# Six residual sub-layers in one program: first-batch work beside the layer norm, one block for a skipped path, earlier weight loads

## The chip, the cores and the metric

The kernel runs on 1 core of one Trainium2 chip. The metric is the device time of one execution in microseconds (us). All sizes below are fp32 unless another type is named.

## The reference

The program takes x [4, 128, 128] (4 batches, 128 tokens, width 128) and a context of [4, 2048, 128], and adds six sub-layers to x, each on the layer norm of x:

```python
x = x + L0_xattn(layernorm(x), ctx, ctx, fside, mask, wq,bq, wk,bk, wv,bv, wo,bo)
x = x + L0_attn (layernorm(x), Wq, Wk, Wv, Wg, bg, Wdl, Lparam, Wo, ln_g, ln_b)
x = x + L0_ffn  (layernorm(x), Wg, W1..W3, b1..b3, A1..A3, B1..B3)
x = x + L1_xattn(layernorm(x), ctx, Wq,bq, Wk,bk, Wv,bv)
x = x + L1_attn (layernorm(x), weight_qkv, out_w, out_b)
x = x + L1_ffn  (layernorm(x), gate_w, Wg, Wu, Wd)
```

- L0_xattn is a cross attention with 16 heads of width 8 over 2048 keys; a mask takes keys out, the softmax's result is multiplied by fside [4, 128, 2048], and an output projection follows. L1_xattn is the same without mask, fside and output projection.
- L0_attn ("retention") has 8 heads of width 128 with causal scores, decay and level weights, and a norm with gain and bias at its end.
- L0_ffn has 8 experts of hidden width 256 with low-rank additions, the top 2 for each token. L1_ffn has 8 experts that choose tokens.
- L1_attn is a self attention whose projection runs partly in fp16.

## The kernel before

There is no scheduler. The program is a row of `nc.Block()`s, written out by hand; in each block every engine has its own straight program, engines meet through semaphores, and at the end of a block all of them wait for one another. So an instruction starts once its engine reached it, its semaphores are there, and the blocks ahead are closed. SP issues every DMA, in order, on one queue.

The names and lines that matter:

- **Constants** (block at L101): SP loads x (L104), DVE fills small tiles (L109 to L115), POOL makes the identity `ident`, masks and selectors (L121 to L145).
- **layer_norm(load)** (L153, block at L157): SP issues the loads that it is given (`load`), DVE takes the statistics (`bn_stats` L167, `bn_aggr` L170, `var_eps` L172), POOL the power -0.5 (L181), DVE scales (L175), PE turns the result (L187), ACT copies it to `xT` (L193). Every sub-layer begins with it.
- **cross_attention(layer, w, masked)** (L502). `load` (L589 to L606) issues wq, wk, wv, bk, bq, bv (L594), the context's first two groups of 512 rows (L596) and, in layer 0, the mask's keys (L599), wo, bo (L601, L602) and two groups of fside (L604); the weights all count on one semaphore, `w_in`. It runs in the layer norm's block. The main block (L608) begins on PE with `pe.wait_ge(w_in, W_ALL)` and the query projection (L816), then for batch 0, group by group of 512 keys: turn the context rows (`turn`, L697), keys (`keys_step`, L709, stored as two fp16 halves by ACT L906 and DVE L1030, with their largest value L1033), values (`values_step`, L721), the turned fside (`sides_step`, L736), and once the split queries (`queries`, L749). The copy of the turned rows is ACT's in layer 0 (L899) and DVE's in layer 1 (L1022). SP stores the keys of half a batch to a DRAM scratch (`store_keys`, L620) and loads them back four heads at a time (`stack`, L635). Then come 128 units of scores (L784), exponentials on ACT (L942), the product with fside on DVE (L1073) and the sums with the values (L799, L808). The next batch's keys and values are made between the units.
- **Tail and choice**: a block at L1173 ends the last batch; DVE adds the result to x only if `safe` (a test of the range of the scores) is 1.
- **general_attention** (L197): the path for `safe` = 0, four blocks (L244, L340, L436, L466), after each cross attention. In each block every engine loads `safe` into a register and branches over its program (`unless_safe`). With these inputs all of them are skipped.
- **retention** (L1238): ten weight DMAs (`load`, L1263 to L1273) in the layer norm's block, all on `w_loaded`; a block at L1276 in which PE folds the weights (wk with wq L1285, the turned wo L1289, wz L1291, wo with wv L1294), ACT and DVE copy, and SP meanwhile issues the loads of the next sub-layer (`lora.load`, L1617 to L1632); then the block of the attention proper (L1343, first matmul L1347).
- **lora_ffn** (L1634) and **choice_ffn** (L1915) share `expert_sum` (L1497, block L1510). choice_ffn issues its four loads in its layer norm's block (L1932 to L1935), and its first matmul (L1943) waits for all four. **banded_attention** (L1784) loads three tiles likewise.

```python
for dst, src in ((wq[:], w["wq"]), (wk[:], w["wk"]), (wv[:], w["wv"]),
...
    sp.dma_start(dst, src).then_inc(w_in, 16)
```
```python
layer_norm(load)
with nc.Block() as block:
```
```python
pe.wait_ge(w_in, W_ALL)
for b in range(B):
    last = nc.tensor.matmul(bank[5][:, b * D:(b + 1) * D], xT[:, b * P:(b + 1) * P], wq[:],
                            start=True, stop=True)
last.then_inc(q_summed, 1)
```

## Time and profile before

| | |
|---|---|
| median of 3 runs | 742.68 us (741.46, 742.68, 743.99) |
| the profiled execution's own time | 743.97 us |
| its span in the trace | 742.3 us, so 1.7 us lie around it |
| busy: PE, DVE, ACT, POOL | 604.1, 365.4, 384.8, 12.8 us (81, 49, 52, 2% of the span) |
| TensorE's granted clock, mean | 0.917 |
| DMA | 62.48 MB, mean 84 GB/s |
| instructions | 18347 |

An execution is one profiled run on the core. Busy time is the union of an engine's instructions; waits, branches and DMA issues are not counted in it. "SPq" marks SP's queue, where a DMA issue has the length of its issuing. In a timeline a row with "x4" stands for four instructions that follow each other, its length is that of all of them, and the brackets behind it hold the engine's idle time before it and what ended it. "PEclk" is the clock that TensorE was granted, as a share of full speed.

### The profile page before, as it was taken

What the parts mean: (1) busy time and instruction counts of PE and PEld (TensorE: products, weight loads), DVE (VectorE), ACT (ScalarE), POOL (GpSimd) and SP (SyncE); (2) the same over time, 40 slices, a digit from 0 to 9 for tenths busy, and PEclk for the clock granted to TensorE, in tenths of its full rate; (3) what the DMA queues carried; (4) which work ended last, traced back from release to release, by engine and by line L of the source; (5) the groups of instructions that cost most, each with busy time, mean ns of one, the idle gap of its engine ahead of it and who ended that gap; (6) DMA issues with size and microseconds to landing.
All of it is one profiled execution on the core that took longest, in us unless ns stands there. A gap on an engine that the chain in (4) does not pass through costs nothing. (4 is left out here: it accounts for less than half of the span.)

```text
span 742.3 us, 18347 instructions
## 1 busy us (share of the span) xinstructions
PE 604.1 (81%) x7793; PEld 363.6 (49%) x7793; DVE 365.4 (49%) x615; ACT 384.8 (52%) x478; POOL 12.8 (2%) x30
## 2 busy tenths in 40 slices
PE   2859999999999963699399986499899999443697
PEld 1525545554554532367396654255455454222465
DVE  1548879988988961222451554323233321242144
ACT  1447876776778730444023222388787889321221
POOL 2000000000000000000100001000000000010000
PEclk9969999999999995899789996799999999865699
DMA  3593985786504006650000002865666522004100
GB/s 97 114 169 74 202 210 103 185 204 100 101 31 59 2 2 161 205 192 1 0 2 1 1 4 71 160 113 89 99 101 114 103 57 34 3 18 133 37 1 14
DMA packets 54677, 62.48 MB, mean 84 GB/s; under 512 B 10217, under 2 KB 36545, under 8 KB 53569
## 3 DMA queue, kind: packets, MB, share of 16 engines
q1 hardware_dynamic: 54592, 61.27, 39.0%
q8 instruction: 64, 1.05, 0.7%
q14 instruction: 21, 0.16, 0.1%
HBM read 50.50 MB, written 10.75 MB: 83 GB/s over the span
## 5 line engine op out<-in xcount | busy, mean ns | idle before, releaser
L1073 DVE TENSOR_TENSOR xa_g_ring<-xa_e_ring,xa_gpT 128x1024 f32<-128x1024 f32 x128 | 153.5, 1221 | 31.7 <-ACT xa_e_ring L942 28.5
L942 ACT ACTIVATE xa_e_ring<-banks,xa_neg 128x1024 f32<-128x1024 f32 x128 | 140.9, 1113 | 32.4 <-PE banks L784 31.8
L942 ACT ACTIVATE xa_e_ring<-banks 128x1024 f32<-128x1024 f32 x128 | 122.7, 1030 | 26.2 <-PE banks L784 26.2
L784 PE MATMUL banks<-xa_q_blocks,xa_kstack 64*128 64x256 f16 x1024 | 101.9, 279 | 2.9 <-ACT xa_e_ring L942 2.0
L808 PE MATMUL banks<-xa_e_ring,xa_v 128*9 128x128 f32 x2048 | 80.2, 275 | 0.3 <-issue 0.3
L808 PE MATMUL banks<-xa_g_ring,xa_v 128*8 128x128 f32 x2048 | 80.3, 275 | 0.0
L799 PE MATMUL banks<-xa_e_ring,den_ones 128*9 128x256 f32 x1024 | 80.2, 385 | 0.0
L808 PEld LDWEIGHTS banks<-xa_g_ring,xa_v 128*8 128x8 f32 x2048 | 56.4, 91 | 28.1 <-issue 0.8
L784 PEld LDWEIGHTS banks<-xa_q_blocks,xa_kstack 64*128 64x128 f16 x1024 | 30.2, 95 | 69.3 <-issue 39.4
L808 PEld LDWEIGHTS banks<-xa_e_ring,xa_v 128*9 128x9 f32 x2048 | 43.6, 90 | 27.5 <-issue 27.2
L1030 DVE SCALAR_TENSOR_TENSOR xa_k<-banks,xa_bk,xa_k 128x512 f16<-128x512 f32 x32 | 24.0, 751 | 57.3 <-ACT xa_k L906 57.0
L187 PE MATMUL banks<-ident,xn 128*128 128x128 f32 x24 | 7.5, 467 | 50.3 <-DVE xn L175 50.3
L709 PE MATMUL banks<-xa_ctxT,xa_wk 128*128 128x512 f32 x64 | 37.8, 674 | 7.3 <-DVE xa_ctxT L1022 4.9
L906 ACT ACTIVATE xa_k<-banks,xa_bk 128x512 f16<-128x512 f32 x32 | 22.1, 690 | 36.3 <-PE banks L709 36.3
L721 PE MATMUL banks<-xa_wv,xa_ctxT 128*128 128x128 f32 x256 | 37.6, 292 | 0.1
L193 ACT ACTIVATE xT<-banks 128x512 f32<-128x512 f32 x6 | 3.6, 597 | 64.8 <-PE banks L187 64.8
L721 PEld LDWEIGHTS banks<-xa_wv,xa_ctxT 128*128 128x128 f32 x256 | 32.6, 198 | 6.3 <-issue 3.3
L697 PE MATMUL banks<-ident,xa_ctx_rows 128*128 128x128 f32 x128 | 23.5, 311 | 14.8 <-DMA xa_ctx_rows<-in_ctx_dram 14.5
L187 PEld LDWEIGHTS banks<-ident,xn 128*128 128x128 f32 x24 | 4.4, 181 | 52.7 <-DVE xn L175 51.4
L799 PEld LDWEIGHTS banks<-xa_e_ring,den_ones 128*9 128x9 f32 x1024 | 15.6, 89 | 26.8 <-issue 26.6
L1022 DVE COPY xa_ctxT<-banks 128x512 f32<-128x512 f32 x16 | 11.0, 689 | 33.9 <-PE banks L697 33.9
L697 PEld LDWEIGHTS banks<-ident,xa_ctx_rows 128*128 128x128 f32 x128 | 16.1, 156 | 23.6 <-issue 23.5
(291 smaller groups left out, 746.4 us busy)
## 6 DMA issues: line engine op xcount, KB each, us to landing
xa_kstack<-k_scratch SPq DMA_DIRECT2D x128, 128.0 KB, 5.6
xa_ctx_rows<-in_ctx_dram SPq DMA_DIRECT2D x32, 256.0 KB, 5.5
k_scratch<-xa_k SPq DMA_DIRECT2D x32, 256.0 KB, 2.3
xa_gp<-in_fside_BxSxS_dram SPq DMA_DIRECT2D x16, 256.0 KB, 4.5
xa_mask_rows<-in_mask_BxSxS_ik_dram SPq DMA_DIRECT2D x4, 1024.0 KB
xa_next_rows<-in_mask_BxSxS_ik_dram SPq DMA_DIRECT2D x4, 896.0 KB
ret_lam_scratch<-ret_lam SPq DMA_DIRECT2D x4, 512.0 KB, 4.0
ret_lamw<-ret_lam_scratch SPq DMA_DIRECT2D x4, 512.0 KB, 5.0
```

The source lines that it names most:

```text
L187: last = nc.tensor.transpose(bank[0][:, b * P:(b + 1) * P], xn[:, b, :], ident[:])
L697: last = nc.tensor.transpose(rows_bank(m)[:, c * P:(c + 1) * P], ctx_rows[:, m % 2, c, :], ident[:])
L709: nc.tensor.matmul(keys_bank(b)[:], wk[:], ctxT[:], start=True, stop=True).then_inc(k_summed, 1)
L721: last = nc.tensor.matmul(bank[7][:, c * P:(c + 1) * P], ctxT[:, c * P:(c + 1) * P], wv[:], start=True, stop=True)
L784: last = nc.tensor.matmul(bank[2 * (u % AHEAD) + half][:, rr * 2 * P:(rr + 1) * 2 * P], cols(kstack[rows, b % 2, 2 * hf + rr, :], c, P), q ...
L799: nc.tensor.matmul(bank[6][32 * j:32 * j + DH + 1, 2 * hf * P:(2 * hf + 2) * P], den_ones[:], e_ring[:, k, :, :].rearrange("p (t r i) q -> ...
L808: last = nc.tensor.matmul(bank[6][32 * j:32 * j + VW, r * P:(r + 1) * P], v[:, b % 2, c, 4 * r + j, :], pv_in[:, k, 4 * (j // 2) + 2 * rr ...
L906: nc.scalar.activation(cols(k1, g, GK), keys_bank(b)[:], ACT.Identity, bias=bk[:]).then_inc(k1_out, 1)
L942: nc.scalar.activation(e_ring[:, k, :, :].rearrange("p (r c) t -> p r (c t)", r=2), banks[:, 2 * h:2 * h + 2, :], ACT.Exp, bias=cols(neg, ...
L1022: nc.vector.tensor_copy(ctxT[:], rows_bank(m)).then_inc(ctxT_out, 1)
L1030: nc.vector.scalar_tensor_tensor(out=cols(k2, g, GK), in0=keys_bank(b)[:], scalar=bk[:], in1=cols(k1, g, GK), op0=ALU.add, op1=ALU.subtrac ...
L1073: nc.vector.tensor_tensor(g_ring[:, k, :, :], e_ring[:, k, :, :], bcast(gpT[:, b % 2, c, :], 1, 8), ALU.mult).then_inc(weighted_out, 1)
```

## The change

- The block of constants is gone. POOL and DVE make them at the head of the first cross attention's main block (`make_identity`, `make_masks` on POOL; `make_fills`, `make_pairs` on DVE), and x is loaded there as the fourth DMA.
- In both cross attentions the layer norm has no block of its own: its steps stand in the main block, between the steps of batch 0. Rows, keys, values and sides of group 0 come first; the norm is turned into bank 4 after group 0's sides, the query projection follows the keys of group 1, the split queries the sides of group 1, `spread_queries` comes at group 2, and the mask's keys are turned into bank 0 at group 2.
- The loads stand in the order of use, and their semaphores are split: rows 0, wk and bk on `ctx_in[0]`; wv, bv and rows 1 on `ctx_in[1]`; the rest on `w_in`.
- The general path's four blocks become one. It is still one branch on each engine; the last part, the clearing of the semaphores, waits for the sums.
- Loads are issued earlier: retention's ten at the end of the first cross attention's SP program, the second cross attention's eight in the layer norm's block of lora_ffn, and the banded attention's three and choice_ffn's four at the end of the second cross attention's SP program. The tiles are allocated outside the sub-layers for this (`RetentionWeights`, `CrossWeights`, `BandWeights`, `ChoiceWeights`), and `q_abs`, `q_bound` share memory with `num`.
- Nothing is changed in the 128 units of either attention, in the tails, in retention's own steps, in the experts or in the banded attention's steps.

```diff
-        with nc.Block() as block:
-            @block.sync
-            def _(sp):
-                sp.dma_start(x[:], A["x"].rearrange("b t d -> t b d")).then_inc(x_moved, 16)
...
-                layer_norm(load)
+                norm = LayerNorm()
                 with nc.Block() as block:
                     @block.sync
...
+            def load(self, sp):
+                w = self.w
+                rows_dram = A["ctx_1024"].rearrange("b (g c p) d -> (b g) p c d", p=P, c=CPG)
+                sp.dma_start(self.ctx_rows[:, 0, :, :], rows_dram[0]).then_inc(ctx_in[0], 16)
+                sp.dma_start(self.wk[:], w["wk"]).then_inc(ctx_in[0], 16)
+                sp.dma_start(self.bk[:], w["bk"].rearrange("(d a) -> d a", a=1)).then_inc(ctx_in[0], 16)
+                if self.masked:
+                    sp.dma_start(x[:], A["x"].rearrange("b t d -> t b d")).then_inc(x_moved, 16)
+                sp.dma_start(self.wv[:], w["wv"]).then_inc(ctx_in[1], 16)
+                sp.dma_start(self.bv[:], w["bv"].partition_broadcast(P)).then_inc(ctx_in[1], 16)
+                sp.dma_start(self.ctx_rows[:, 1, :, :], rows_dram[1]).then_inc(ctx_in[1], 16)
...
+                sp.dma_start(self.wq[:], w["wq"]).then_inc(w_in, 16)
+                sp.dma_start(self.bq[:], w["bq"].partition_broadcast(P)).then_inc(w_in, 16)
...
+                        if masked:
+                            weights.load(sp)
                         load_rows(2)
...
+                        load_next(sp)
...
-                        pe.wait_ge(w_in, W_ALL)
-                        for b in range(B):
-                            last = nc.tensor.matmul(bank[5][:, b * D:(b + 1) * D], xT[:, b * P:(b + 1) * P], wq[:],
-                                                    start=True, stop=True)
-                        last.then_inc(q_summed, 1)
+                        def project_queries():
+                            pe.wait_ge(w_in, W_ALL)
+                            pe.wait_ge(xT_ready, norm.k + 1)
...
                         turn(0)
                         for g in range(GPB):
                             keys_step(0, g)
...
+                            if g == 1:
+                                project_queries()
                             if masked and g == 2:
...
+                                turn_keep()
                             if g + 1 < GPB:
                                 turn(g + 1)
                             values_step(0, g)
                             sides_step(0, g)
                             if g == 0:
+                                norm.turn(pe, bank[4])
+                            if g == 1:
                                 queries(0)
                         turn(GPB)
...
-                        dve.wait_ge(w_in, W_ALL)
-                        dve.wait_ge(q_summed, layer + 1)
...
+                        norm.stats(dve)
+                        if masked:
+                            make_pairs(dve)
+                        else:
                             rows_copy(0)
                         for g in range(GPB):
                             keys_step(0, g)
+                            if g == 0:
+                                norm.scale(dve)
+                            if g == 1:
+                                scale_queries()
...
-                layer_norm(load)
+                layer_norm(lambda sp: None)
...
+                    cross_attention(0, cross0, True, ret.load)
...
+                lora_ffn("ffn0", lora, cross1.load)
...
+                def load_last(sp):
+                    band.load(sp)
+                    choice.load(sp)
+
+                cross_attention(1, cross1, False, load_last)
```

The order of the instructions at three places (a row is an instruction, or several like it; written tile, `<-`, tiles read). First PE at the start of the program; L187 (before) and L176 (now) turn the norm, L816 and L848 are the query projection, L697 and L727 turn context rows, L709 and L739 make keys. Before:

```order
L183 UNCONDITIONAL_BRANCH
L187 MATMUL banks<-ident,xn 128x128 x4
L157 UNCONDITIONAL_BRANCH
L676 UNCONDITIONAL_BRANCH
L816 MATMUL banks<-xa_wq,xT 128x128 x4
L697 MATMUL banks<-ident,xa_ctx_rows 128x128 x4
L709 MATMUL banks<-xa_ctxT,xa_wk 128x512
L697 MATMUL banks<-ident,xa_ctx_rows 128x128 x4
L721 MATMUL banks<-xa_wv,xa_ctxT 128x128 x4
L736 MATMUL banks<-ident,xa_gp 128x128 x4
L749 MATMUL banks<-ident,xa_q_live 128x128 x4
L709 MATMUL banks<-xa_ctxT,xa_wk 128x512
```

Now:

```order
L706 UNCONDITIONAL_BRANCH
L727 MATMUL banks<-ident,xa_ctx_rows 128x128 x4
L739 MATMUL banks<-xa_ctxT,xa_wk 128x512
L727 MATMUL banks<-ident,xa_ctx_rows 128x128 x4
L751 MATMUL banks<-xa_wv,xa_ctxT 128x128 x4
L766 MATMUL banks<-ident,xa_gp 128x128 x4
L176 MATMUL banks<-ident,xn 128x128 x4
L739 MATMUL banks<-xa_ctxT,xa_wk 128x512
L848 MATMUL banks<-xa_wq,xT 128x128 x4
L727 MATMUL banks<-ident,xa_ctx_rows 128x128 x4
```

The turned norm and the query projection moved from ahead of the first rows to behind the first and the second group of keys, and between them no block ends.

Second, SP at the start of the program; L104, L594 and L596 (before) are L521 to L534 now. Before:

```order
L104 DMA x<-in_x_dram 128x4x128
L101 UNCONDITIONAL_BRANCH
L158 UNCONDITIONAL_BRANCH
L594 DMA xa_wq<-in_L_xattn_wq_k_dram 128x128
L594 DMA xa_wk<-in_L_xattn_wk_k_dram 128x128
L594 DMA xa_wv<-in_L_xattn_wv_k_dram 128x128
L594 DMA xa_bk<-in_L_xattn_wk_b_dram 128x1
L594 DMA xa_bq<-in_L_xattn_wq_b_dram 128x128
L594 DMA xa_bv<-in_L_xattn_wv_b_dram 128x128
L596 DMA xa_ctx_rows<-in_ctx_dram 128x4x128 x2
```

Now:

```order
L521 DMA xa_ctx_rows<-in_ctx_dram 128x4x128
L522 DMA xa_wk<-in_L_xattn_wk_k_dram 128x128
L523 DMA xa_bk<-in_L_xattn_wk_b_dram 128x1
L525 DMA x<-in_x_dram 128x4x128
L526 DMA xa_wv<-in_L_xattn_wv_k_dram 128x128
L527 DMA xa_bv<-in_L_xattn_wv_b_dram 128x128
L528 DMA xa_ctx_rows<-in_ctx_dram 128x4x128
L531 DMA xa_gp<-in_fside_BxSxS_0_dram 128x512 x2
L533 DMA xa_wq<-in_L_xattn_wq_k_dram 128x128
```

The first context rows moved from the seventh place to the first, and x from the first to the fourth.

Third, DVE at the start of the second cross attention (the norm's L167 to L175 are L156 to L170 now; L1022 and L1068 copy turned rows, L1030 and L1076 store keys). Before:

```order
L167 BN_STATS bn<-x 128x6 x4
L170 BN_AGGR mv<-bn 128x2 x4
L172 TENSOR_SCALAR var_eps<-mv 128x4
L175 TENSOR_SCALAR xn<-x,mv,rstd 128x128 x4
L157 UNCONDITIONAL_BRANCH
L985 UNCONDITIONAL_BRANCH
L1116 TENSOR_TENSOR xa_q_rows<-banks,xa_bq 128x512
L1119 TENSOR_SCALAR xa_q_rows<-xa_q_rows 128x512
L1013 COPY xa_q_live<-xa_q_rows 128x512
L1022 COPY xa_ctxT<-banks 128x512
L1030 SCALAR_TENSOR_TENSOR xa_k<-banks,xa_bk,xa_k 128x512
```

Now:

```order
L156 BN_STATS bn<-x 128x6 x4
L159 BN_AGGR mv<-bn 128x2 x4
L161 TENSOR_SCALAR var_eps<-mv 128x4
L1068 COPY xa_ctxT<-banks 128x512
L1076 SCALAR_TENSOR_TENSOR xa_k<-banks,xa_bk,xa_k 128x512
L1079 TENSOR_REDUCE xa_kmax<-xa_k 128x1
L170 TENSOR_SCALAR xn<-x,mv,rstd 128x128 x4
L1068 COPY xa_ctxT<-banks 128x512
```

The scaling of the norm and the three steps of the queries left the place ahead of the first copy of rows; the scaling now stands between the first keys and the second copy.

## Rows read from the trace of the kernel before

**Rows 1.** Windows by stage, core 0; columns as in the first row of the answer.
```profile
0.00:45.87 45.87, 20.60 (x95) 14.91 (x96) 14.48 (x40) 11.22 (x17) 4.49 (x19) 0.93 0.56 119
45.87:276.21 230.34, 219.52 (x3850) 117.44 (x3849) 197.12 (x211) 166.96 (x179) 0.00 (x0) 0.98 0.52 109
...
443.53:478.73 35.20, 16.77 (x77) 12.07 (x78) 15.71 (x34) 6.56 (x9) 2.01 (x2) 0.72 0.54 112
```

**Rows 2.** Timeline of the first 46 us: start, length, engine, line, operation, [idle before <-releaser].
```profile
0.81 0.44 SPq L104 DMA_DIRECT2D x<-in_x_dram  x1
...
16.02 2.08 PE L816 MATMUL banks<-xa_wq,xT 128*128 128x128 f32 x8 [6.09 <-DMA xa_bo<-in_L_xattn_wo_b_dram]
...
17.88 1.06 PE L697 MATMUL banks<-ident,xa_ctx_rows 128*128 128x128 f32 x4
...
28.77 0.81 SPq L620 DMA_DIRECT2D k_scratch<-xa_k  x2
...
44.85 1.09 PE L697 MATMUL banks<-ident,xa_ctx_rows 128*128 128x128 f32 x4 [7.20 <-DMA xa_ctx_rows<-in_ctx_dram]
45.87 0.61 PE L784 MATMUL banks<-xa_q_blocks,xa_kstack 64*128 64x256 f16 x4
```

**Rows 3.** DMA issues, 0 to 60 us: KB each, median us from issue to landing.
```profile
xa_ctx_rows<-in_ctx_dram SPq DMA_DIRECT2D x7, 256.0 KB, 5.5
...
x<-in_x_dram SPq DMA_DIRECT2D x1, 256.0 KB, 2.9
...
xa_bk<-in_L_xattn_wk_b_dram SPq DMA_DIRECT2D x1, 0.5 KB, 2.1
```

**Rows 4.** Waits of DVE over the whole run: us in total, times, longest us.
```profile
DVE bn L167 <- PEq L466: 11.7, 2, 6.0
...
DVE bn L167 <- PEq L1510: 0.3, 1, 0.3
```

**Rows 5.** Timeline, 281 to 304 us: retention's layer norm and weight folds.
```profile
281.98 0.87 DVE L167 BATCH_NORM_STATS2 bn<-x 128x6 f32<-128x128 f32 x4 [5.77 <-PEq L466]
...
286.28 0.60 ACT L193 ACTIVATE xT<-banks 128x512 f32<-128x512 f32 x1 [13.09 <-PE banks L187]
...
288.85 0.29 SPq L1617 DMA_DIRECT2D ffn_wg<-in_L_ffn_Wg_dram  x1
...
292.12 3.53 PE L1285 MATMUL banks<-ret_wk,ret_wq 128*128 128x128 f32 x16 [5.87 <-DMA ret_ln_b<-in_L_attn_ln_b_dram]
...
300.08 1.08 ACT L1306 ACTIVATE ret_wvo<-banks 128x512 f32<-128x512 f32 x2 [3.31 <-PE banks L1294]
301.81 1.53 SPq L1632 DMA_DIRECT2D ffn_b_down<-in_L_ffn_b_dram  x1
...
303.90 0.94 PE L1347 MATMUL banks<-ret_wzT,xT 128*128 128x104 f32 x3 [3.85 <-PEq L1276]
```

**Rows 6.** Timeline, 443 to 479 us: start of the second cross attention.
```profile
443.85 0.87 DVE L167 BATCH_NORM_STATS2 bn<-x 128x6 f32<-128x128 f32 x4 [0.32 <-PEq L1510]
...
445.17 0.17 DVE L172 TENSOR_SCALAR var_eps<-mv 128x4 f32<-128x4 f32 x1
...
446.46 1.12 DVE L175 TENSOR_SCALAR xn<-x,mv,rstd 128x128 f32<-128x128 f32 x4 [1.12 <-POOL rstd L181]
...
454.75 0.68 DVE L1022 COPY xa_ctxT<-banks 128x512 f32<-128x512 f32 x1
...
463.35 0.81 SPq L620 DMA_DIRECT2D k_scratch<-xa_k  x2
...
478.73 0.61 PE L784 MATMUL banks<-xa_q_blocks,xa_kstack 64*128 64x256 f16 x4
```

**Rows 7.** Timeline, 681 to 692 us: start of the last feed-forward.
```profile
681.48 0.60 ACT L193 ACTIVATE xT<-banks 128x512 f32<-128x512 f32 x1 [7.96 <-PE banks L187]
...
690.04 1.87 PE L1943 MATMUL banks<-ffn_gate_w,xT 128*128 128x8 f32 x8 [8.60 <-DMA ffn_wd<-in_L_ffn_Wd_dram]
```

**Rows 8.** Window from the last transposes ahead of the first scores on.
```profile
44.85:52.50 7.65, 7.14 (x65) 3.17 (x69) 4.63 (x4) 5.83 (x6) 0.00 (x0) 0.50 0.85 200
```

599 lines of the change are left out of this document (328 added, 271 removed).

## The prediction

> **What bounds the kernel now.** I read the windows by stage first [rows 1], to see what share of a stage is matmul time. From 45.87 to 276.21 us, the units of the first cross attention, PE is busy 219.52 of 230.34 us at a clock of 0.98: a change that touches nothing there wins nothing there. The first 45.87 us hold only 20.60 us of PE, the 35.20 us at the start of the second cross attention 16.77. So the time to be had lies in the starts of stages, where I went from the windows to the timeline, and asked of each start which wait ends last.
>
> *First start.* PE's first real work waits for weights: the query projection at 16.02 us, behind 6.09 us of idle that the last of the weights (bo) ended, and only behind it the first context rows at 17.88 [rows 2]. From these rows a chain runs: keys of two groups stored at 28.77, scratch, stack, and the first scores at 45.87 [rows 2]. Nothing before 17.88 is needed by this chain but rows, wk and the identity.
>
> *General path.* DVE waits 11.7 us in two waits (6.0 at most) at the norm behind the last general block, while behind a plain block it waits 0.3 [rows 4].
>
> *Retention.* xT is begun at 286.28, the weight folds begin at 292.12, after 5.87 us that the last of ten weight loads ended, and are over with ACT's copies at 300.08 + 1.08. But the block ends later: SP issues the next loads from 288.85 to 301.81 + 1.53 = 303.34, and the first matmul of the next block, at 303.90, waited for the block, not for the folds [rows 5].
>
> *Second cross attention.* The norm's statistics are done at 445.17 + 0.17 = 445.34, the first copy of turned rows comes at 454.75, the first key store at 463.35, the first scores at 478.73 [rows 6].
>
> *Last feed-forward.* xT is there at 682.08, the gating matmul starts at 690.04, after 8.60 us idle ended by the load of wd [rows 7].
>
> **The change part by part**, against the profiled execution (743.97 us).
>
> *A, first start.* SP's first issue is at 0.81 and one takes 0.44 [rows 2]. Rows 0, wk and bk go out first: bk at about 0.81 + 0.49 + 0.44 = 1.74, and lands 2.1 later at 3.8 [rows 3]; rows 0, 256 KB like x, take x's 2.9 and land at 3.7. I say 4.1 for the first transposes. From the first transposes to the key store it took 28.77 - 17.88 = 10.89 us [rows 2]. The new order swaps the split queries (four transposes) for the norm's (four transposes) in group 0, and puts the query projection, eight matmuls in 2.08 us at this pace [rows 2], ahead of later turns only. So about 4.1 + 10.9 = 15.0, and I add 1.0, because rows 1 now leave behind x, wv and bv and may land as late as the 5.5 of [rows 3] behind an issue at 3.5, against a second turn wanted about 3.7 after the first: 16.0. From the store to the first scores it took 45.87 - 28.77 = 17.10, which goes through scratch and stack, and through the fifth group of context rows, whose transposes stand ahead of the scores [rows 2]; these transfers keep their order, so 17.1 stay: scores at 33.1, **12.8 us** earlier. Bounds: 13.8 without the added 1.0; 10.8 if rows 1 or the slow clock cost 3. Half speed is already in these terms: the 1.06 us of the first transposes at 17.88 is that of the ones at 44.85 (1.09) [rows 2], in a window with a clock of 0.50 [rows 8]. x leaves fourth, at about 2.2, lands at 5.1; from the statistics to the scaling it takes 446.46 - 443.85 = 2.6, so with the 1.1 of the scaling the norm is ready at about 9, while PE turns it only behind group 0's keys, values and sides, some two thirds into the 10.9, at about 11: these steps cover it. Were x 3 us later, the cover would be gone, and each us more would cost one. The constants block is in the 12.8 already (its close is ahead of the first row); POOL's identity is needed at 4.1 and is its first work.
>
> *B, general path.* Two times four blocks are skipped in 11.7 us; less two plain ends of 0.3 that is 11.1 for eight, 1.39 each. Six go: **8.0 us** on the path, since all engines stand at these blocks. Bounds: 6.0 if a larger body is dearer to branch over, 8.8 if the ones that go are the dear ones.
>
> *C, retention.* Its loads now end during the units. The folds could begin at 286.88 + 0.3 instead of 292.12, 4.9 earlier, and the chain of folds would be over at 301.16 - 4.9 = 296.3. But SP's issues, in one queue with 1.5 to 3.5 us for the large ones, set the block's end. Before, they started at 288.85, after the ten loads; now right after the norm's block, at 287.2: **1.7 us**. Of the earlier start more may come if those issues were slow because the ten loads filled the queue ahead of them; then the folds' end counts, and the gain is 303.34 - 296.3 = 7.1 at most. At least 1.2, were the issues up to 0.5 slower. I take 1.7, as the row of the last block's wait names the block and not the folds.
>
> *D, the second cross attention's eight loads* go into a norm's block of about 5 us, the banded attention's three beside them to the end of SP's program in the units. Hidden: 0. Their cover is the 4.9 us of the norm (281.98 to 286.88 in [rows 5]); eight issues of 0.44 are 3.5, and if the block ended with them none of it would show.
>
> *E, second cross attention.* With rows and weights there, the first copy of rows needs only the statistics, in front of it on DVE: 445.4 instead of 454.75. Copy to store took 463.35 - 454.75 = 8.60, and the scaling of the norm, 1.12, now stands between the first keys and the next copy: 9.8. Store at 455.2, **8.1 us** earlier; store to first scores 15.38 as before, through the same transfers. Bounds: 10.4 if PE does not fall to half speed here, 6 if the query work that moved between groups 1 and 2 delays the store.
>
> *G, last feed-forward.* Gating starts 0.3 behind xT, at 682.4 instead of 690.04: **7.6 us**, with little to argue: the load was the only other wait.
>
> Sum: 12.8 + 8.0 + 1.7 + 8.1 + 7.6 = 38.2, so 743.97 - 38.2 = 705.8 for an execution like the profiled one. The median of the runs shown is 1.3 below it, so **704.5 us**. By the bounds, 31.6 (10.8 + 6.0 + 1.2 + 6.0 + 7.6) to 47.7 (13.8 + 8.8 + 7.1 + 10.4 + 7.6), which gives 695.0 to 711.1 against the median.
>
> **A rule against the trace.** PE works at a clock of 0.98 in the units and at 0.50 right behind the wait for rows [rows 1, 8], so idle at a start is paid again in slow work behind it: 7.65 us of window, PE busy for 7.14 of them, at half speed. The Trainium skill, TensorE: Matmul & The Clock Gate, in its part on thin-M matmuls, says that waits for DMA let the clock fall and that work kept together keeps it up. The trace agrees. My sum takes the starts' later halves with their old durations, so the clock is a rival.
>
> **The rivals.**
>
> *Clock.* Shorter gaps (8.60 us at the gating, 5.87 at the folds) could keep TensorE at full speed behind them. At most half of the work in such windows is won: 7.14 / 2 = 3.6 us behind one start, and two or three starts of this kind have less PE work; I give 4 more us than the sum: about 700. Against it, the waits ahead of the first scores (7.20 us in [rows 2]) stay in both attentions.
>
> *The folds, not SP, end retention's block.* Then C is 7.1 and the time 704.5 - 5.4 = 699. For it: the issues from 295 to 303 are long, which a full queue makes; against it: they carry the most bytes and would be long alone.
>
> *The larger skipped body.* If a branch over one body of four costs more than one over a quarter, B falls: at 3.4 us for each of the two that stay (2.0 more than 1.39) the time is 708.5. For it: eight skips cost 1.39 each where a plain end costs 0.3 [rows 4], so the skip itself costs a good us. The Trainium skill, Runtime: NRT & Kernel Launch, section on instruction fetch, holds that a branch whose target lies outside the fetched window makes the engine wait for a fetch; no row here parts that from the register load.
>
> *The head start is not kept.* The query path now begins at group 1; if scores wait for `q_blocks` and not for the stack, A and E shrink by 2 to 3 each: about 709. Against it: in the old run the queries were spread long before the stack was in.
>
> *Slower.* TensorE at half speed in the units. PE's 219.52 us there, if the throttle granted half, would cost one us for each us of it: from 38 us at half speed on, the gain is gone, and at 45 the time is about 750. It would come if the stage ran into its units without the work that raised the clock. Against it: the old run entered them at 0.50 too and still has 0.98 over the stage [rows 1, 8].
>
> **How the numbers follow.** Forecast as summed 0.60, clock 0.14, folds 0.08, larger body 0.09, head start lost 0.07, slower by the clock in the units 0.01, and 0.01 for no change, if several losses met. About 0.3% (2.2 us) is what a measurement of this kernel can tell from no change. All cases but the last two are faster by far more: faster 0.98, same 0.01, slower 0.01. The forecast's own bounds reach from 695 to 711; the rivals lie within or near them. Range 696 to 712.
>
> **What would show it right or wrong.** In the new trace: first scores at about 33 us, with the first key store at 16; DVE's wait behind each general path at about 1.7 us instead of 5.9; the folds' first matmul right after the norm's block while that block still ends with SP's last issue; between the statistics and the first scores of the second cross attention 33.4 - 8.1 = 25.3 us; the gating matmul within 0.5 us of xT. The units of the first attention must keep their 230 us. Wrong would be: a first start over 36 us, a general path over 3 us, or units that grew.

## The result and the profile after

The changed kernel takes 713.58 us (median of 6 runs, 709.03 to 715.45). The kernel before, run beside it, takes 745.6 (6 runs, 741.46 to 750.52). The ratio is 0.9556, with a 95% interval of 0.9503 to 0.9608. The profiled execution took 709.49 us, its span is 707.8, against 742.3 before: 34.5 us less, where 38.2 were forecast.

From the page of the changed kernel, the rows of PE's busy time, of its granted clock and of the DMA share in 40 slices:

```profile
PE 605.5 (86%) x7793; PEld 363.3 (51%) x7793; DVE 364.9 (52%) x615; ACT 384.9 (54%) x478; POOL 12.8 (2%) x30
...
PEclk9889999999999996899879999899999999966799
DMA  5966983984519003640000001965665619100000
```

PE is as busy as before (605.5 against 604.1 us), in a shorter span. So all of the gain is idle time of PE.

**The stages.** Each is read from the timeline, between the same events in both kernels: first scores of an attention (start), x written (end), first statistics of a norm (start), first matmul of retention's second block, first gating matmul.

| stage | before | after | gain | forecast |
|---|---|---|---|---|
| A: start to first scores | 45.87 | 32.45 | 13.4 | 12.8 |
| units and tail of the first attention | 230.34 | 233.68 | -3.3 | 0 |
| B: both general paths | 5.77 + 5.95 | 1.99 + 2.23 | 7.5 | 8.0 |
| C: retention's norm and folds | 21.91 | 19.70 | 2.2 | 1.7 |
| retention proper and first feed-forward | 139.95 | 141.29 | -1.3 | 0 |
| E: second attention to its first scores | 34.88 | 25.22 | 9.7 | 8.1 |
| units and tail of the second | 164.35 | 164.21 | 0.1 | 0 |
| banded attention | 28.15 | 28.45 | -0.3 | 0 |
| G: last norm to gating | 12.86 | 5.20 | 7.7 | 7.6 |
| last feed-forward from gating | 52.26 | 53.37 | -1.1 | 0 |
| sum | 742.3 | 707.8 | 34.5 | 38.2 |

The windows of four of these stages, columns as in [rows 1]:

```profile
0.00:32.45 32.45, 18.65 (x94) 13.54 (x95) 14.14 (x40) 11.11 (x17) 4.49 (x19) 0.96 0.79 168
32.45:266.13 233.68, 220.94 (x3850) 117.80 (x3849) 197.12 (x211) 166.97 (x179) 0.00 (x0) 0.98 0.57 118
...
287.83:429.12 141.29, 125.42 (x703) 92.20 (x704) 53.52 (x134) 43.70 (x75) 2.15 (x3) 0.92 0.13 45
429.12:454.34 25.22, 13.62 (x76) 9.58 (x78) 15.42 (x34) 6.56 (x9) 1.97 (x2) 0.98 0.63 125
```

The first attention's units hold 220.94 us of PE where they held 219.52 [rows 1], in 233.68 us instead of 230.34. The second attention's start has a clock of 0.98, where it had 0.72. The clock of the first row is no measure: it reads full speed until 29.8 us, but in the timeline the first keys' two matmuls take 2.07 us (at 6.78) and the next two 1.10 (at 13.05), so the first of them ran at half.

The start of the program, in the changed kernel's timeline, answers to [rows 2]:

```profile
0.81 0.44 SPq L521 DMA_DIRECT2D xa_ctx_rows<-in_ctx_dram  x1
...
5.01 1.09 PE L727 MATMUL banks<-ident,xa_ctx_rows 128*128 128x128 f32 x4 [5.01 <-DMA xa_bk<-in_L_xattn_wk_b_dram]
...
15.68 0.81 SPq L641 DMA_DIRECT2D k_scratch<-xa_k  x2
...
31.43 1.09 PE L727 MATMUL banks<-ident,xa_ctx_rows 128*128 128x128 f32 x4 [5.28 <-DMA xa_ctx_rows<-in_ctx_dram]
...
32.45 1.46 PE L814 MATMUL banks<-xa_q_blocks,xa_kstack 64*128 64x256 f16 x12
```

The first context rows are turned at 5.01 us (4.1 forecast), the first keys stored at 15.68 (16.0), and the first scores stand at 32.45 (33.1). They still wait for the fifth group's rows, as before. So the three parts of A were not met one by one: the start came 0.9 later, since bk left at 1.84 and landed 3.0 us later, not 2.1, and the way to the store took 10.7 us where 11.9 were summed, since the 1.0 added for rows 1 was not needed.

DVE's wait behind the general paths, the row that answers to [rows 4], and retention's start, which answers to [rows 5]:

```profile
DVE bn L156 <- PEq L282: 4.2, 2, 2.2
```

```profile
268.13 1.09 DVE L156 BATCH_NORM_STATS2 bn<-x 128x6 f32<-128x128 f32 x4 [1.99 <-PEq L282]
...
273.59 3.75 PE L1354 MATMUL banks<-ret_wk,ret_wq 128*128 128x128 f32 x16 [0.94 <-PEq L186]
...
282.65 1.09 ACT L1375 ACTIVATE ret_wvo<-banks 128x512 f32<-128x512 f32 x2 [4.18 <-PE banks L1363]
...
286.68 0.61 SPq L1701 DMA_DIRECT2D ffn_b_down<-in_L_ffn_b_dram  x1
...
287.83 0.51 PE L1416 MATMUL banks<-ret_wzT,xT 128*128 128x104 f32 x1 [5.21 <-PEq L1345]
```

The folds start at 273.59, right behind the norm's block, and ACT's copies are over at 283.74. But the next block's matmul starts at 287.83, behind SP's last issue (286.68 + 0.61), as forecast. SP's row of issues takes 13.7 us (273.55 to 287.29), where it took 14.5 before (288.85 to 303.34).

The second cross attention, which answers to [rows 6], and the gating matmul, which answers to [rows 7]:

```profile
429.12 0.87 DVE L156 BATCH_NORM_STATS2 bn<-x 128x6 f32<-128x128 f32 x4 [0.32 <-PEq L1579]
429.12 0.63 PE L727 MATMUL banks<-ident,xa_ctx_rows 128*128 128x128 f32 x4 [1.49 <-PEq L1579]
...
430.51 0.68 DVE L1068 COPY xa_ctxT<-banks 128x512 f32<-128x512 f32 x1
...
431.25 1.12 PE L739 MATMUL banks<-xa_ctxT,xa_wk 128*128 128x512 f32 x2 [1.51 <-DVE xa_ctxT L1068]
...
438.82 0.81 SPq L641 DMA_DIRECT2D k_scratch<-xa_k  x2
...
453.32 1.08 PE L727 MATMUL banks<-ident,xa_ctx_rows 128*128 128x128 f32 x4 [5.58 <-DMA xa_ctx_rows<-in_ctx_dram]
...
454.34 1.46 PE L814 MATMUL banks<-xa_q_blocks,xa_kstack 64*128 64x256 f16 x12
```

```profile
653.52 0.60 ACT L181 ACTIVATE xT<-banks 128x512 f32<-128x512 f32 x1 [7.95 <-PE banks L176]
...
654.43 1.85 PE L2034 MATMUL banks<-ffn_gate_w,xT 128*128 128x8 f32 x8 [0.94 <-PEq L186]
```

### The profile page after: what moved, and what is told of

It is laid out like the page before. It is cut to its first block and busy times, and to the rows that moved or that the text cites. A ratio compares the mean times of both kernels' runs of the same rounds, so it can differ in the third digit from the quotient of the medians.

```text
span 707.8 us, 18187 instructions
## 1 busy us (share of the span) xinstructions
PE 605.5 (86%) x7793; PEld 363.3 (51%) x7793; DVE 364.9 (52%) x615; ACT 384.9 (54%) x478; POOL 12.8 (2%) x30
## 3 DMA queue, kind: packets, MB, share of 16 engines
q8 instruction: 64, 1.05, 0.7%
## 5 line engine op out<-in xcount | busy, mean ns | idle before, releaser
L838 PEld LDWEIGHTS banks<-xa_e_ring,xa_v 128*9 128x9 f32 x2048 | 43.8, 90 | 29.8 <-issue 29.4
L1076 DVE SCALAR_TENSOR_TENSOR xa_k<-banks,xa_bk,xa_k 128x512 f16<-128x512 f32 x32 | 24.0, 750 | 56.4 <-ACT xa_k L950 56.2
L739 PE MATMUL banks<-xa_ctxT,xa_wk 128*128 128x512 f32 x64 | 37.1, 661 | 5.0 <-DVE xa_ctxT L1068 3.5
L727 PE MATMUL banks<-ident,xa_ctx_rows 128*128 128x128 f32 x128 | 22.4, 302 | 17.4 <-DMA xa_ctx_rows<-in_ctx_dram 10.9
L176 PE MATMUL banks<-ident,xn 128*128 128x128 f32 x24 | 7.0, 431 | 30.9 <-DVE xn L170 30.9
L727 PEld LDWEIGHTS banks<-ident,xa_ctx_rows 128*128 128x128 f32 x128 | 14.9, 150 | 25.1 <-issue 23.7
L1068 DVE COPY xa_ctxT<-banks 128x512 f32<-128x512 f32 x16 | 11.0, 689 | 31.5 <-PE banks L727 31.5
L1625 ACT ACTIVATE ffn_act<-banks 128x512 f32<-128x512 f32 x16 | 9.6, 597 | 32.2 <-PE banks L1588 32.2
```

The lines of the kernel that those rows point to most:

```text
L727: last = nc.tensor.transpose(rows_bank(m)[:, c * P:(c + 1) * P], ctx_rows[:, m % 2, c, :], ident[:])
L739: nc.tensor.matmul(keys_bank(b)[:], wk[:], ctxT[:], start=True, stop=True).then_inc(k_summed, 1)
L838: last = nc.tensor.matmul(bank[6][32 * j:32 * j + VW, r * P:(r + 1) * P], v[:, b % 2, c, 4 * r + j, :], pv_in[:, k, 4 * (j // 2) + 2 * rr ...
L1076: nc.vector.scalar_tensor_tensor(out=cols(k2, g, GK), in0=keys_bank(b)[:], scalar=bk[:], in1=cols(k1, g, GK), op0=ALU.add, op1=ALU.subtrac ...
```

## The experiments

Each kernel is the changed kernel but for the edit shown. "Pause" below is explained at the first experiment. The stages of all runs, from their own profiles, and what their times gave:

| run | A | units 1 | general, both | C | ret. + ffn | E | units 2 | G | span | median | ratio to before, 95% |
|---|---|---|---|---|---|---|---|---|---|---|---|
| changed kernel | 32.45 | 233.68 | 4.2 | 19.70 | 141.29 | 25.22 | 164.21 | 5.20 | 707.8 | 713.58 | 0.9556 (0.9503 to 0.9608) |
| e1 | 33.40 | 232.55 | 4.2 | 19.74 | 141.27 | 25.48 | 164.50 | 5.20 | 707.9 | 710.76 | 0.9541 (0.9499 to 0.9584) |
| e2 | 32.13 | 232.05 | 4.3 | 19.91 | 139.97 | 26.71 | 164.58 | 5.20 | 705.0 | 707.72 | 0.9492 (0.9451 to 0.9534) |
| e3 | 32.51 | 231.39 | 4.3 | 22.69 | 142.87 | 25.95 | 165.19 | 5.20 | 710.9 | 712.75 | 0.9550 (0.9504 to 0.9596) |
| e4 | 31.37 | 234.84 | 4.2 | 20.73 | 140.11 | 26.02 | 163.63 | 5.19 | 707.2 | 709.65 | 0.9517 (0.9478 to 0.9555) |
| e5 | 34.17 | 234.25 | 11.5 | 19.17 | 139.95 | 25.81 | 164.99 | 5.20 | 715.2 | 718.98 | 0.9634 (0.9560 to 0.9709) |
| e6 | 32.25 | 235.53 | 3.9 | 19.62 | 141.14 | 30.11 | 162.94 | 5.19 | 712.4 | 714.92 | 0.9585 (0.9523 to 0.9648) |
| e7 | 32.00 | 232.93 | 4.2 | 20.28 | 142.94 | 29.72 | 164.55 | 5.20 | 712.9 | 715.18 | 0.9575 (0.9508 to 0.9642) |
| e8 | 36.24 | 233.04 | 4.2 | 20.14 | 140.95 | 25.45 | 163.66 | 5.20 | 710.7 | 717.33 | 0.9615 (0.9551 to 0.9679) |
| e9 | 31.73 | 232.98 | 4.2 | 15.05 | 139.05 | 26.44 | 161.86 | 5.20 | 698.0 | 705.39 | 0.9438 (0.9398 to 0.9478) |
| e10 | 31.17 | 229.40 | 4.2 | 15.51 | 139.16 | 26.03 | 162.58 | 5.20 | 694.8 | 703.49 | 0.9431 (0.9396 to 0.9466) |
| e11 | 33.10 | 237.53 | 4.2 | 19.60 | 139.94 | 26.74 | 163.15 | 13.06 | 717.4 | 720.35 | 0.9637 (0.9585 to 0.9689) |
| e12 | 32.42 | 231.31 | 4.2 | 19.62 | 140.75 | 25.67 | 165.85 | 5.20 | 705.4 | 706.87 | 0.9479 (0.9445 to 0.9513) |

Intervals of neighbours overlap, so a verdict on one stage is taken from the profile of that stage, not from the medians. There is one profile for each kernel, and stages vary with the same instructions in them: A from 31.2 to 34.2 us (all but e8), C from 19.2 to 20.7 (without e3, e9, e10), E from 25.2 to 26.7 (without e6, e7), the second units from 161.9 to 165.9. G (without e11) and the waits at the general path (without e5) vary by less than 0.1, but for the second wait in e6, 1.88 instead of 2.23. Where only a stage's length is compared, a difference within such a spread shows nothing.

### e1: the changed kernel again

The 3.3 us that the first attention's units had grown by lay mostly in one place. PE's rows of the changed kernel's timeline, around unit 106:

```profile
222.34 0.62 PE L829 MATMUL banks<-xa_e_ring,den_ones 128*9 128x256 f32 x8
222.78 0.60 PE L838 MATMUL banks<-xa_g_ring,xa_v 128*8 128x128 f32 x10
225.22 0.40 PE L838 MATMUL banks<-xa_g_ring,xa_v 128*8 128x128 f32 x6 [1.84 <-issue]
```

Line 838 is a run of sixteen equal matmuls that wait for nothing between them. After ten of them PE stands for 1.84 us, and the row names no releaser ("issue"). That is the pause. The DMA queues of the same kernel from 210.5 to 222.5 us, to 0.9 us before it:

```profile
## 3 DMA queue, kind: packets, MB, share of 16 engines
q1 hardware_dynamic: 2519, 1.99, 102.0%
```

No packet of an instruction queue is among them, while the 16 engines were full (102%) with the last stack of keys and, right behind it, retention's 2 MB of weights. Over the whole run the page has 64 packets, 1.05 MB, in queue q8 and 0.16 MB in q14; PE has 15,586 of the 18,187 instructions, so I take q8's packets of 16 KB for PE's pages. The trace does not say whose they are. By this reading PE got no new page for 12 us.

> The changed kernel as it is, a second profile and more times. Stall theory (a page of PE's instructions comes late because the retention weights fill the DMA queues behind the last stack of keys): the units of the first cross attention again hold one pause of PE in the middle of a run of equal matmuls of 1 to 3 us, while those loads are under way, and the stage from first scores to x takes 232 to 234 us. Chance theory (the pause of 2.2 us was a single event of that execution): no such pause, and the stage takes 230 to 231 us as before the change.

The pause came again, at the same matmuls, with 2.0 us of idle; the stage took 232.55. Chance is out. The median of this second set of six, 710.76, lies 2.8 us under the first set's.

### e2: the loads behind the last stacks let go one by one

```diff
+                        def pace(i):
+                            sp.wait_ge(scores_out, U0 + (B - 1) * NU + 8 + 4 * min(i, 5))
...
+                    pace(i)
                     sp.dma_start(dst[:], src.rearrange("(h s) d -> s h d", h=HA)).then_inc(loaded, 16)
```

> The loads issued behind the last stack of each cross attention (retention's; the banded attention's and the last feed-forward's) are let go one by one, every four units, so that no burst of 2 MB or more forms. Stall theory: no pause of PE inside a run of equal matmuls in the last 24 units, first attention 2 us shorter than in the changed kernel, second about 1 us shorter, 2 to 4 us less in all. Chance theory: no difference over 1 us. Another: the loads end too late and the retention's folds wait, 1 us or more longer at its start.

The pause in the first attention is gone. Windows of the changed kernel:

```profile
217.00:222.70 5.70, 5.70 (x124) 2.91 (x124) 5.25 (x5) 4.71 (x6) 0.00 (x0) 1.00 1.15 209
222.70:225.30 2.60, 0.76 (x21) 0.37 (x12) 2.10 (x2) 0.87 (x1) 0.00 (x0) 1.00 1.12 316
```

and of this one:

```profile
217.00:222.70 5.70, 5.70 (x125) 2.89 (x124) 4.99 (x5) 4.73 (x5) 0.00 (x0) 1.00 0.56 103
222.70:225.30 2.60, 2.60 (x60) 1.32 (x63) 2.48 (x3) 2.23 (x2) 0.00 (x0) 1.00 0.24 72
```

In the 2.6 us of the second window PE works for 0.76 us in the first kernel and for all of them in the second. A page of instructions came within the last stack's transfers (211 to 220 us), with no weights behind them:

```profile
## 3 DMA queue, kind: packets, MB, share of 16 engines
q1 hardware_dynamic: 612, 0.99, 87.0%
q8 instruction: 1, 0.02, 1.3%
```

In the second attention a pause of 1.66 us remained, at 590.2, though its loads were let go one by one as well, so it is not their burst that makes one there: the last stack is under way. The stage was not shorter (164.58), so that half of the expectation failed. The first attention was 1.6 us shorter than in the changed kernel and only 0.5 us shorter than in e1, since in this execution units 64 to 68 took 9.01 us, where they took 7.66 and 7.84.

### e3: retention's loads back in its norm's block

```diff
-                layer_norm(lambda sp: None)
+                layer_norm(weights.load)
...
-                    cross_attention(0, cross0, True, ret.load)
+                    cross_attention(0, cross0, True, lambda sp: None)
```

> Retention's ten loads go back into its layer norm's block, all else as changed. SP-bound theory (the fold block ends with SP's last issue): this costs only the ten issues' time ahead of the next loads, 1.7 us at the stage's start, and the units win the 2.2 us of the pause back, so that the whole is the same within 1 us. Fold-bound theory: the stage's start is 5 us longer, and the whole 3 to 5 us.

No pause in the first attention, which took 231.39. Retention's start took 22.69 us, 3.0 more, between the two expectations. The folds began 5.7 us later (11.21 us behind the statistics instead of 5.47), yet the block lost only 3.0, since it ended with SP's last issue:

```profile
285.58 1.08 ACT L1375 ACTIVATE ret_wvo<-banks 128x512 f32<-128x512 f32 x2 [3.53 <-PE banks L1363]
287.62 0.47 SPq L1701 DMA_DIRECT2D ffn_b_down<-in_L_ffn_b_dram  x1
...
288.62 2.00 PE L1416 MATMUL banks<-ret_wzT,xT 128*128 128x104 f32 x8 [3.08 <-PEq L1345]
```

ACT's copies end at 286.66, SP's issue at 288.09, the next block starts at 288.62. So SP's issues end this block too, and they took 14.0 us with the ten loads ahead of them: those loads did not make them long. Behind the block retention's own part, up to the next norm's statistics, took 63.55 us instead of 61.83, since TensorE was at half its clock for 10.2 us from 288.1 on, for 6.8 from 285.8 on in the changed kernel. The median ratio is the changed kernel's: this move, the one that C priced, wins nothing in the whole.

### e4: retention's large loads issued twice

```diff
+                self.load(sp)
+                sp.wait_ge(self.loaded, 160)
+                for dst, src in ((self.wq, self.w["wq"]), (self.wk, self.w["wk"]), (self.wv, self.w["wv"])):
+                    sp.dma_start(dst[:], src.rearrange("(h s) d -> s h d", h=HA)).then_inc(self.loaded, 16)
+                sp.dma_start(self.wo[:], self.w["wo"]).then_inc(self.loaded, 16)
...
-                        pe.wait_ge(w_loaded, 160)
+                        pe.wait_ge(w_loaded, 224)
```

> The four large retention loads (2 MB) are issued once more, into the same tiles, as soon as the first ten have landed; nothing else is changed, the folds wait for both. Stall theory: one or two more pauses of PE of 1 to 3 us inside runs of equal matmuls, near the second burst, so the first attention is 1 to 5 us longer than in the changed kernel. Chance theory: nothing longer, since the second burst lies wholly beside the units.

One pause (1.73 us), at the first burst, as before; none at the second, whose loads SP issued from 228.98 to 232.93. The stage is 1.2 us longer than in the changed kernel, but by other groups of units (24 to 32 took 16.41). The theory as I had put it ("a burst of 2 MB makes a pause") was wrong in this point. What differs is what lies ahead of the burst: the first is issued right behind the last stack, the second when nothing else is under way.

### e5: four blocks again in the general path

The function `general_attention` is that of the kernel before.

> The general path has its four blocks again, all else as changed. Each skipped block costs the same (theory of the forecast): the two waits of DVE behind the general path grow from 2.0 and 2.2 us to 5.8 and 5.9, 7.5 us in all, and the kernel is 7 to 8 us longer. Larger-body theory: the one block that stays was dearer than a quarter, so the first of four costs less than now and the total grows by over 8 us.

```profile
DVE bn L156 <- PEq L480: 11.5, 2, 5.8
```

11.5 us in two waits, against 4.2: 7.3 for six blocks, 1.2 each. The one that stays, and holds the bodies of all four, costs 2.0 and 2.2, less 0.3 for a plain end 1.7 and 1.9: somewhat dearer than 1.2, by half a microsecond, not by two. This execution showed a second price of the pause. The clock row falls behind it:

```profile
223.50:226.80 3.30, 1.33 (x28) 0.51 (x20) 1.89 (x2) 0.76 (x2) 0.00 (x0) 0.99 1.10 326
226.80:230.20 3.40, 3.40 (x48) 1.56 (x44) 1.32 (x2) 2.13 (x2) 0.00 (x0) 0.50 0.27 61
230.20:233.00 2.80, 2.80 (x68) 1.38 (x60) 2.09 (x2) 1.91 (x2) 0.00 (x0) 1.00 0.01 3
```

After the pause TensorE had half its clock (0.50) for 3.4 us, and the four units 104 to 108 took 9.16 us instead of 5.24. The same was seen in e6 (9.09) and e11 (9.19), not in e1, whose pause was as long (2.00) and whose four units took 7.62.

### e6: a block of its own for the second attention's norm

```diff
-                norm = LayerNorm()
+                norm = LayerNorm() if masked else layer_norm(lambda sp: None)
```

with the norm's steps in the main block for layer 0 alone.

> The second cross attention has its layer norm in a block of its own again, ahead of its main block, but its loads stay early and the steps' order of batch 0 stays. Forecast's view: the first copy of rows waits for the whole norm and a close of a block, about 4.5 us instead of none, and 1.1 of it is given back since the scaling leaves the chain of the keys: start to first scores 28.5 to 29.5 instead of 25.2 to 25.5. Rival: what brought the gain was the clock and the loads, so it is under 27.

```profile
435.74 1.09 PE L728 MATMUL banks<-ident,xa_ctx_rows 128*128 128x128 f32 x4 [0.94 <-PEq L186]
```

30.11 us, a little over the expected 28.5 to 29.5: the norm beside batch 0 is worth 4.9 of E's 9.7, or 3.4 against the longest E of the kernels that share it (26.7). A part of this is the clock: TensorE was at half in the first turns (1.09 us for four, 0.63 in the changed kernel).

### e7: the second attention's loads at the head of its block

```diff
-                        if masked:
-                            weights.load(sp)
+                        weights.load(sp)
...
-                lora_ffn("ffn0", lora, cross1.load)
+                lora_ffn("ffn0", lora, lambda sp: None)
```

> The second cross attention's eight loads are issued at the head of its own block (in the changed kernel's order, rows first), all else as changed. Rows, wk and bk would then land 4.1 us after the block's start as in the first attention, where they landed 4.2 after the first issue, so 4 us are lost in front of the first turn, and 1.5 to 2 more if TensorE falls to half speed in that gap: start to first scores 29 to 31.5 us. If the early loads count for little: under 27.

29.72 us: the early loads are worth 4.5 of E (3.0 against the longest), the lower clock included. TensorE's pace is halved as well, the keys' row has 2.08 where the changed kernel has 1.12:

```profile
430.15 0.87 DVE L156 BATCH_NORM_STATS2 bn<-x 128x6 f32<-128x128 f32 x4 [0.32 <-PEq L1578]
...
433.55 1.12 PE L726 MATMUL banks<-ident,xa_ctx_rows 128*128 128x128 f32 x4 [4.88 <-DMA xa_bk<-in_L_xattn_bk_dram]
...
435.45 2.08 PE L738 MATMUL banks<-xa_ctxT,xa_wk 128*128 128x512 f32 x2 [0.78 <-DVE xa_ctxT L1067]
```

### e8: the old order of loads at the start

```diff
-                sp.dma_start(self.ctx_rows[:, 0, :, :], rows_dram[0]).then_inc(ctx_in[0], 16)
...
                 if self.masked:
                     sp.dma_start(x[:], A["x"].rearrange("b t d -> t b d")).then_inc(x_moved, 16)
+                sp.dma_start(self.wq[:], w["wq"]).then_inc(w_in, 16)
...
+                sp.dma_start(self.ctx_rows[:, 0, :, :], rows_dram[0]).then_inc(ctx_in[0], 16)
```

> At the start of the program the loads are issued in the order of the kernel before (x, wq, wk, wv, bk, bq, bv, rows 0, rows 1, mask, wo, bo, sides), in the one block with its split semaphores. Order theory: rows 0 leave eighth, 3.3 us later, and land about 5 us after they are issued, at 9.5 to 10 us instead of 4.9, so the first scores come 4 to 5 us later (36.5 to 38). Block theory (the gain at the start comes from taking weights, norm and constants off the path, not from the order): under 1.5 us later.

```profile
4.22 0.43 SPq L529 DMA_DIRECT2D xa_ctx_rows<-in_ctx_dram  x1
...
9.45 1.09 PE L726 MATMUL banks<-ident,xa_ctx_rows 128*128 128x128 f32 x4 [9.45 <-DMA xa_ctx_rows<-in_ctx_dram]
```

First scores at 36.24, 3.8 later than in the changed kernel, just short of the expected 36.5 and later than in each of the twelve other kernels with the new order (31.2 to 34.2): of A's 13.4 us the order of the loads is 3.8, or 2 to 5 by that spread. The rest should come from taking the norm, the query weights and the block of constants off the path; no run takes these apart.

### e9: the feed-forward's loads issued a block later

```diff
-                        load_next(sp)
...
                             sp.dma_start(lamw[:, b, :, :], skewed).then_inc(lamw_ready, 16)
+                        load_next(sp)
```

> The loads of the first feed-forward are no longer issued in retention's fold block but by SP in the next block, behind the gather of the level weights. SP-bound theory: the fold block then ends with ACT's last copy (283.7 in the changed kernel, against SP's last issue at 287.3), so the stage's start is 3.6 us shorter, 16 to 16.5 instead of 19.7, and the whole 3 to 4 us. Rival: the block's end waits for something else, nothing gained; or the feed-forward waits for its weights and gives it back (its norm block to the next one over 80 us).

```profile
275.71 1.09 PE L1354 MATMUL banks<-ident,ret_wo 128*128 128x128 f32 x8
...
280.35 1.09 ACT L1371 ACTIVATE ret_wvo<-banks 128x512 f32<-128x512 f32 x2 [3.32 <-PE banks L1359]
...
281.75 1.11 PE L1412 MATMUL banks<-ret_wzT,xT 128*128 128x104 f32 x8 [1.43 <-PEq L1345]
```

The block now ends with ACT's copies (281.44) and retention's start takes 15.05 us, 4.65 less: the 3.6 of SP's issues, and about one more because TensorE came back to full speed inside the folds (the turned wo in 1.09 us, 1.91 in the changed kernel). The feed-forward did not wait for its weights (139.05 us to its end). The whole fell by more than the expected 3 to 4 us, by 9.8 in the span and by 0.0118 in the ratio, some 9 us. 2.2 of the span lie in retention and the feed-forward and 2.4 in the second units, whose compute instructions are the same; why they were shorter was not tested.

### e10: both

The edits of e2 and e9 together.

> Both of the former at once: the feed-forward's loads behind the gather, and the loads behind the last stacks let go one by one. The two act in different stages, so the gains add: 3.6 from the fold block and 2.2 from the pause of PE, 702 to 703 us of span where the changed kernel has 707.8. If one hides the other: 704 or more.

No pause in the first attention (229.40 us, less than in the kernel before), retention's start 15.51. The span, 694.8, is over 7 us under the expected 702 to 703, but the profiled execution (696.54 us) was the shortest of its six; the median, 703.49, less the 1.7 around the span, is 701.8. Against e9 the median fell by 1.9 us, less than two sets of runs of one kernel differ (2.8, e1), so that the two gains add is not shown by the times.

### e11: the last feed-forward's loads back

```diff
-                layer_norm(lambda sp: None)
+                layer_norm(weights.load)
...
                 def load_last(sp):
                     band.load(sp)
-                    choice.load(sp)
```

> The last feed-forward's four loads (3.1 MB) go back into its layer norm's block, all else as changed. The gating matmul then starts 12.8 us after the norm's statistics, not 5.2, and the units of the second attention get no burst behind their last stack: if that burst causes pauses of PE there (1.1 and 1.5 us were seen), the stage is 1 to 1.5 us shorter, so the whole is 6 to 7.7 us longer.

Gating starts 13.06 us behind the statistics, 7.9 later. The second attention's units took 1.06 less, which is within their spread, and a pause of 0.84 us stood at the last stack (597.2) with the banded attention's three loads alone behind it. The whole was 9.6 longer in the span, since this execution also had a pause with half clock in the first attention (9.19 for units 104 to 108); in the median ratio it was 0.8% of 746, 6 us.

### e12: the burst alone, later

```diff
+                        sp.wait_ge(scores_out, U0 + (B - 1) * NU + 12)
                         load_next(sp)
```

> Retention's ten loads go out all at once, as in the changed kernel, but only once unit 108 has its scores, when the last stack of keys has long landed. Burst theory: any burst of 2 MB delays a page of PE's instructions, so the pause moves from units 104 to 108 to units 112 to 120, and the kernel is as long as the changed one. Backlog theory (the page waits only where the loads are stacked behind the stack's own slow transfers; the second burst of the run with the loads issued twice made no pause): units 104 to 108 take 5.2 us again, no group of four units behind them is over 0.5 us longer than in the kernel before, and the first attention is 2 to 4 us shorter than in the changed kernel.

```profile
228.00:233.00 5.00, 5.00 (x115) 2.52 (x108) 4.60 (x5) 4.21 (x5) 0.00 (x0) 1.00 1.13 320
```

PE works for all 5.00 us of the burst, at full clock, with the DMA engines as full (1.13) as in the changed kernel's window of the pause. Units 104 to 108 took 5.25, and units 108 to 127 took 27.46 us, as in the kernel before (27.47). The backlog theory holds.

All fourteen profiles together: the time from the exponentials of unit 104 to those of unit 108 is 5.24 or 5.25 us in the five kernels whose retention loads do not follow directly on the last stack (before, e2, e3, e10, e12), and 7.07 to 9.19 in the nine in which they do, mean 7.97: 2.7 us, up to 3.9 where the clock fell.

The traces' single packets of q8 bear out that it is the page that PE waits for. In the nine, 11.8 to 12.7 us lie between the starts of the two packets around the last stack, in the five 8.1 to 8.6. The late packet starts 0.7 to 1.2 us before PE stops, so the pause did not delay it, and PE goes on 1.4 to 1.6 us behind that packet's end, in all nine. So it is for the stops in the second attention: each one of 0.4 us or more without a releaser ends 1.2 to 1.9 us behind the end of a q8 packet. One of them is in the kernel before (0.89 us, at 530.7, 14.3 us between packets), so the change did not bring in the stop as such.

## Why the prediction was wrong

**The priced terms held.** A 13.4 for 12.8, B 7.5 for 8.0, C 2.2 for 1.7, E 9.7 for 8.1, G 7.7 for 7.6: 40.5 where 38.2 were forecast. (B's 8.0 is a slip of its own working: six blocks of 1.39 are 8.3.) Their mechanisms held too: e8 parts the order of loads from the rest of A, e5 prices a skipped block, e9 shows that SP's issues and not the folds end retention's block, e6 and e7 part E into the norm (4.9) and the loads (4.5), and e11 gives G back. A came out by parts that missed in both ways, as said at its rows. C's 2.2 is SP's row of issues that starts 1.45 us earlier behind the statistics and is 0.74 shorter; in the kernels that share it, it took 13.4 to 14.8 us, so the 0.74 may be chance. The rival with a dearer single body is out at its price (it asked 3.4 for each; 1.7 and 1.9 came). The folds rival is out, e9 against the changed kernel, and so is the thought that a queue filled by the ten loads made the issues slow (14.0 us with them ahead, in e3). The lost head start is out: both attentions have their first scores right behind the last turned rows. E was larger than the sum because TensorE stayed at full speed there, the clock rival in one place: the keys' matmuls took 1.12 instead of 2.08 us, and the way from the first copy of rows to the store 8.31 us, where 9.8 were summed.

**The step that failed is the zero for what was not touched.** The prediction said of retention's loads that they "now end during the units" and gave the units no cost, and the clock was a rival for the starts on its gaining side and for the units on its losing side, but the feed-forwards' clock was left as it was. "Units that grew" stood among its own signs of being wrong. Three stages grew by 5.7 us together:

- *Units of the first attention, 3.3.* 2.2 of it is the pause (units 104 to 108 took 7.46 us, 5.24 before), and e1, e2, e3, e4 and e12 show what makes it: loads that follow directly on the last stack of keys. That they do it by holding up PE's pages is read from the packets, in all fourteen profiles alike. The sum had covered the loads by free time on their own queue, and not asked whose transfers pass the same 16 engines. The Trainium skill, Runtime: NRT & Kernel Launch, section on instruction fetch, says that each engine's sequencer fetches its program through a DMA queue of its own in blocks and that this is mostly hidden. The trace agrees with the first half by its instruction packets (64 of 16 KB in q8), and the 12 us without one show where the second ends. I had read that section for the branches alone. The other 0.9 lies in units 24 to 32 (15.94 against 15.02 us), in a group that varied from 14.96 to 16.42 in these fourteen profiles with the same code; it is no effect of the change that I could show.
- *Retention and first feed-forward, 1.3, and last feed-forward, 1.1.* Of their own instructions none was moved. The eight loads that now stand in the first feed-forward's norm block cost nothing, as forecast (D): without them, in e7, that part is as long (79.35 us, 79.46 with them). Retention's own part is unchanged, 61.83 for 61.82; all of the 1.3 lies in the feed-forward, 79.46 for 78.13, and no wait is new. The clock's low stretch lies otherwise. The window of this stage in the kernel before:

```profile
303.87:443.83 139.96, 124.16 (x703) 90.72 (x703) 53.48 (x133) 43.70 (x75) 2.15 (x3) 0.93 0.11 39
```

PE's busy time is 1.3 us longer in the changed kernel's row above, for the same matmuls. In the changed kernel TensorE had half its clock from 347.3 us for 17.1 us:

```profile
347.30:364.40 17.10, 10.49 (x48) 9.88 (x49) 11.71 (x33) 2.19 (x10) 1.15 (x2) 0.50 0.18 50
```

and in the kernel before, at the same place of the program, for 13.6:

```profile
363.60:377.20 13.60, 7.23 (x32) 6.62 (x33) 9.60 (x23) 0.60 (x1) 1.15 (x2) 0.50 0.00 1
```

It ends 14.7 us behind the norm's first statistics in the changed kernel and 11.5 before, and the whole 1.3 us comes between: there single matmuls take 0.42 us instead of 0.27. In the last feed-forward the low stretch reaches 10.3 us behind the first gating matmul, 8.0 before, and the 1.1 us comes there. The nine other kernels with the same instructions took 78.1 to 79.4 us for this feed-forward, and 139.9 to 141.3 for the stage but for e3 (142.87, told there). So this is where a low stretch happens to begin and end; what fixes that was not tested.

**The anchor and the spread.** 713.58 lies 9.1 us over the forecast. 2.9 of these is the median of before itself, 742.68 in the runs shown and 745.6 beside the changed kernel. 3.7 is the difference of the two sums above. The remaining 2.5: the profiled execution was the second shortest of its six, 4.1 under its median, where that of before was 1.6 under its own. Each of the first two was enough: without the 2.9 the time is 710.7, without the 5.7 it is 707.9, both inside the range. And the miss was a matter of luck too, since it is 1.6 us beyond the range's end, and the same kernel in e1 has a median of 710.76, inside it. What an execution of 714 us does differently from the profiled one of 709, no profile shows. The pause, which costs between 1.8 and 3.9 us, and the groups of units that vary while a stack is loaded, could carry it; that stays open. The range of 696 to 712 was too narrow by this: it was made of the terms' bounds and had nothing in it for untouched stages, which here moved by up to 3 us.

## What to carry to other kernels

A load that is moved into a busy stage is free for its own queue, but its packets share the DMA engines with the instruction fetches of the engine that is busiest: place it where no backlog lies ahead of it, or let it go in parts, and look for idle time with no releaser in runs of equal instructions, and beside it for the time between two instruction packets. In a fold or set-up block look at what the queue engine issues there for later stages: it can be what the block waits for (e9: 4.65 us for one moved line). And leave room in the range for stages that the change does not touch, since their clock and their fetches shift with it: here stages with the same instructions differed by up to 4 us from kernel to kernel.

## What the runs showed of the hardware

- At the last stack of the first attention PE stood for 1.45 to 2.00 us without a releaser in all nine profiles in which 2 MB of loads followed directly on the 1 MB stack, and in none of the five in which they did not; a burst of the same size alone made no pause, at the same DMA share (1.13 in e12, 1.12 in the changed kernel's window).
- PE went on 1.4 to 1.6 us behind the end of a late q8 packet in all nine, and these packets came 11.8 to 12.7 us behind their forerunners, where 8.1 to 8.6 were seen without a stop.
- The same kind of stop, 0.3 to 1.7 us, stands in the second attention of the thirteen other profiles at the last stack of keys, with the large loads behind it and without (0.84 in e11).
- In three of the nine (e5, e6, e11) a pause of 1.97 to 2.00 us was followed by half clock for 3.4 us, which cost about 1.5 more; in e1 one of 2.00 was not.
- A block that all engines branch over cost 1.2 us in this program, and the single one that holds the bodies of four 1.7 and 1.9 (e5); a plain block's end 0.3.
